# Three pairs per chunk split by ScalarE and an accumulating DMA, half tiles stacked, rings of two

## The diff under test

Segment strings now hold 7 F, 7 P, 7 D and 3 A pairs per chunk (before: 8 F, 9 P, 7 D). Of the F pairs one has a single tile, before and after. For an A pair ScalarE writes the high part and, in a second instruction, its negative into loA; GpSimd then issues a DMA that adds the product zA to it. The half-filled last tile of layers 1 and 2 (pair slot 9, kind D now, F before) is loaded twice, onto both halves of the partitions: its high part lies in the lower half, its low part in the upper, and TensorE takes both in two matmuls. Ids are loaded into a buffer of their own and copied by GpSimd. The ring of zP and that of hiP go from three to two. The first load of rot is cut in two. The orders of TensorE, ScalarE and GpSimd work are new.

```diff
 VECTOR = {
     "0": "PFPF",
-    "H": "DPlDPlDFFl",
-    "1": "PDPFlFDPlDPFl",
+    "H": "DAlDPlFDAl",
+    "1": "PDFAlPDFFlPDl",
     "T": "PDFl",
 }
 TENSOR = (
-    "0h0 top1 top2 0h1 0h3 dense 0l0 Hh0 Hh1 Hh2 Hl0 0h2 0l2 Hl2 Hh3 Hh4 Hh5 Hl1 top3 half0 Hl4 Hh6 "
-    "1h1 1h3 1h0 Hl3 1h4 1h2 1l0 1l1 1h6 1h5 half1 1l5 1l2 1h9 1h7 1l6 1l7 1h8 1l8 Th2 Th0 Tl0 Th1 "
-    "Tl1"
+    "dense 0h1 top2 0h3 0h0 top1 0h2 0l0 Hh0 0l2 Hl0 Hh1 Hh2 Hh4 Hh3 Hl2 Hl3 Hh5 Hl5 half0 Hh6 1h0 "
+    "Hl1 1h1 1h2 1l1 half1 1l0 1h4 1h5 top3 1h3 1h6 1h7 1l4 1h8 1l5 Hl6 1h9 1l9 1l3 1l8 Th1 Th2 Tl1 "
+    "Th0 Tl0"
...
-RF, RPZ, RPH, RPL, RDH, RDL = 2, 3, 3, 2, 2, 2
+RF, RPZ, RPH, RPL, RDH, RDL = 2, 2, 2, 2, 2, 2
+RA = 2
...
-AHEAD_FIELDS = 10
+FIRST_TILES = 3
+AHEAD_FIELDS = 13
...
+    2, 2, 2, 2, 0, 3, 3,
+    1, 1, 2, 3, 3, 1, 2,
+    2, 0, 0, 0, 0, 0, 3,
+    0, 1, 4, 2, 0, 0, 0,
 ]
-LATE_SLOTS, EARLY_FROM = 19, 22
+LATE_SLOTS, EARLY_FROM = 16, 18
...
+def stacked(seg, pos):
+    return LAYER[seg] > 0 and slot_of(seg, pos) == TILES // 2 - 1
...
+        zA = sb("zA", [P, RA, 2, CHUNK])
+        hiA = sb("hiA", [P, 2, CHUNK], F32R)
+        loA = sb("loA", [P, RA, 2, CHUNK], F32R)
...
-                sp.dma_start(ids_sb[:, :], ins["ids"][bass.ds(b * P, P), :]).then_inc(s_ids, 16)
+                sp.dma_start(ids_in[:, :], ins["ids"][bass.ds(b * P, P), :]).then_inc(s_ids, 16)
...
-                sp.dma_start(rot[:, :, :], x0_rows(1, col, [[PITCH, P], [SHIFTS * PITCH, TILES0], [1, CHUNK]])
-                             ).then_inc(s_rot, 16)
+                tiles = TILES0
+                if first(b) and k == 0:
+                    tiles = TILES0 - FIRST_TILES
+                    sp.dma_start(rot[:, :FIRST_TILES, :], x0_rows(1, col, [[PITCH, P], [SHIFTS * PITCH, FIRST_TILES],
+                                                                          [1, CHUNK]])).then_inc(s_rot_first, 16)
+                sp.dma_start(rot[:, TILES0 - tiles:, :], x0_rows(1 + SHIFTS * (TILES0 - tiles), col, [
+                    [PITCH, P], [SHIFTS * PITCH, tiles], [1, CHUNK]])).then_inc(s_rot, 16)
...
-                sp.dma_start(bcB[:, GROUP * q:GROUP * (q + 1), :],
-                             x0_rows(5 * (q + 2), b * BCOLS + k * CHUNK,
-                                     [[PITCH, P], [11 * PITCH, GROUP], [1, CHUNK]])).then_inc(s_bcB[q], 16)
+                row, col = 5 * (q + 2), b * BCOLS + k * CHUNK
+                tiles = GROUP if q < GROUPS_B - 1 else GROUP - 1
+                sp.dma_start(bcB[:, GROUP * q:GROUP * q + tiles, :],
+                             x0_rows(row, col, [[PITCH, P], [11 * PITCH, tiles], [1, CHUNK]])).then_inc(s_bcB[q], 16)
+                if tiles < GROUP:
+                    sp.dma_start(bcB[:, GROUP * q + tiles, :],
+                                 x0_rows(row + 11 * tiles, col, [[0, 2], [PITCH, HALF], [1, CHUNK]])
...
-            sp.wait_ge(s_early, 16 * EARLY_FIELDS)
-            sp.wait_ge(s_gather, gathered(0))
+            sp.wait_ge(s_ids_copied, 1)
             load_ids(1)
             sp.wait_ge(s_x0w[0], 16)
             load_rot(0, 0)
...
+                        if not last(b):
+                            sp.wait_ge(s_ids_copied, b + 2)
+                            load_ids(b + 2)
...
+            def low_by_dma(st, seg, i):
+                n = st.n("A", seg, i)
+                rows = P if LAYER[seg] else ROWS0
+                pool.wait_ge(s_minusA, st.count("A", n + 1))
+                pool.sem_inc(s_beginA, 1)
+                pool.dma_start(loA[:rows, n % RA, :, :], zA[:rows, n % RA, :, :], accum_op=ALU.add
+                               ).then_inc(s_loA[n % RA], 16)
...
+            def copy_ids(b):
+                pool.wait_ge(s_ids, 16 * b + 16)
+                nc.gpsimd.tensor_tensor(ids_sb[:, :], ids_in[:, :], zeros[:, :], ALU.add).then_inc(s_ids_copied, 1)
+                pool.wait_ge(s_ids_copied, b + 1)
+            copy_ids(0)
...
+                            if kind == "A" and st.has(seg):
+                                low_by_dma(st, seg, i)
...
+                elif kind == "A":
+                    act.wait_ge(s_mulA, st.count("A", n + 1))
+                    wait_count(act, s_highA, st.count("A", n))
+                    nc.scalar.activation(hiA[:rows, :, :], zA[:rows, n % RA, :, :], ACT.Copy).then_inc(s_hiA, 1)
+                    wait_count(act, s_usedA, st.count("A", n + 1 - RA))
+                    nc.scalar.activation(loA[:rows, n % RA, :, :], zA[:rows, n % RA, :, :], ACT.Copy,
+                                         scale=-1.0).then_inc(s_minusA, 1)
                 else:
...
+                elif kind == "A":
+                    wait_count(dve, s_loA[n % RA], 16 * st.count_in_slot(n))
+                    nc.vector.tensor_tensor(zA[:rows, n % RA, 0:tiles, :], x0, xk, ALU.mult).then_inc(s_mulA, 1)
...
+                if stacked(seg, PAIRS[seg].index(("D", i))):
+                    nc.vector.tensor_tensor(loD[:, n % RDL, 0, :], zD[:, 0, :],
+                                            hiD[:, n % RDH, 0, :].bitcast(F32), ALU.subtract)
+                    nc.vector.tensor_tensor(hiD[HALF:, n % RDH, 1, :], zD[HALF:, 1, :],
+                                            hiD[HALF:, n % RDH, 1, :].bitcast(F32), ALU.subtract).then_inc(s_loD, 1)
+                    return
...
+                elif kind == "A":
+                    z = hiA[:rows] if part == "h" else loA[:rows, n % RA]
+                    ready, used = (s_hiA if part == "h" else s_loA[n % RA]), s_usedA
...
+                halves = kind != "F" and stacked(seg, pos)
                 terms = [(x[:rows, weight(seg, pos, j)[1], :], z[:, j, :])
-                         for j in range(tiles_of(seg, pos)) for x in weights]
+                         for j in range(1 if halves else tiles_of(seg, pos)) for x in weights]
+                if kind == "F" and stacked(seg, pos):
+                    terms[1] = (wF[:HALF, weight(seg, pos, 1)[1], :], z[:HALF, 1, :])
+                if halves and part == "l":
+                    both = (hiP if kind == "P" else hiD)[:, n % (RPH if kind == "P" else RDH), 1, :]
+                    terms += [(x[:, weight(seg, pos, 1)[1], :], both) for x in (wL, wH)]
...
-        tiles[HALF:, TILES - 1] = 0.0
+        tiles[HALF:, TILES - 1] = tiles[:HALF, TILES - 1]
...
+    nc = bacc.Bacc("TRN2", target_bir_lowering=False, num_devices=1, dynamic_dma_scratch_size=8192)
```

More of the change, by code:

```diff
@@ L44 @@
 TENSOR = (
-    "0h0 top1 top2 0h1 0h3 dense 0l0 Hh0 Hh1 Hh2 Hl0 0h2 0l2 Hl2 Hh3 Hh4 Hh5 Hl1 top3 half0 Hl4 Hh6 "
-    "1h1 1h3 1h0 Hl3 1h4 1h2 1l0 1l1 1h6 1h5 half1 1l5 1l2 1h9 1h7 1l6 1l7 1h8 1l8 Th2 Th0 Tl0 Th1 "
-    "Tl1"
+    "dense 0h1 top2 0h3 0h0 top1 0h2 0l0 Hh0 0l2 Hl0 Hh1 Hh2 Hh4 Hh3 Hl2 Hl3 Hh5 Hl5 half0 Hh6 1h0 "
+    "Hl1 1h1 1h2 1l1 half1 1l0 1h4 1h5 top3 1h3 1h6 1h7 1l4 1h8 1l5 Hl6 1h9 1l9 1l3 1l8 Th1 Th2 Tl1 "
+    "Th0 Tl0"
 ).split()
 SCALAR_AT = {
-    "top2": ("H", 3),
[L53 to L62, removed]
+    "top3": ("T", 0),
+    "rep": ("T", 0),
+    "dense": ("H", 4),
+    "maps2": ("H", 2),
+    "maps1": ("0", 1),
+    "maps0": ("H", 4),
+    "half1": ("T", 2),
+    "embD": ("H", 5),
+    "top1": ("1", 4),
+    "half0": ("1", 2),
+    "top2": ("H", 3),
 }
@@ L66 @@
     "add01": ("H", 0),
-    "add2": ("H", 1),
+    "add2": ("1", 0),
 }
-RF, RPZ, RPH, RPL, RDH, RDL = 2, 3, 3, 2, 2, 2
+RF, RPZ, RPH, RPL, RDH, RDL = 2, 2, 2, 2, 2, 2
+RA = 2
 COPIES = 5
 EARLY_FIELDS = 32
-AHEAD_FIELDS = 10
+FIRST_TILES = 3
+AHEAD_FIELDS = 13
 WARM = 10
@@ L90 @@
 PAIRS = {seg: [(kind, KINDS[seg][:p].count(kind)) for p, kind in enumerate(KINDS[seg])] for seg in SEGMENTS}
[L91 to L94, removed]
+COUNT = {kind: {seg: KINDS[seg].count(kind) for seg in SEGMENTS} for kind in "FDPA"}
+BEFORE = {kind: {seg: sum(COUNT[kind][x] for x in SEGMENTS[:SEGMENTS.index(seg)]) for seg in SEGMENTS} for kind in "FDPA"}
+PER_STEP = {kind: sum(COUNT[kind].values()) for kind in "FDPA"}
+AHEAD = {kind: COUNT[kind]["0"] + COUNT[kind]["1"] for kind in "FDPA"}
 PARTS = [x for x in TENSOR if x[0] in LAYER]
@@ L141, in build @@
         bias, bt1, bt2, wt3 = columns[:, 0:3], columns[:, 3:7], columns[:, 7:9], columns[:, 9:11]
+        ids_in = sb("ids_in", [P, FIELDS], I32)
         ids_sb = sb("ids_sb", [P, FIELDS], I32)
+        zeros = sb("zeros", [P, FIELDS], I32)
         emb = sb("emb", [P, FIELDS, D])
@@ L185, in build @@
         s_ids = sem("s_ids_in")
+        s_ids_copied = sem("s_ids_copied")
+        s_zeros = sem("s_zeros_ready")
         s_early = sem("s_first_fields_gathered")
@@ L193, in build @@
         s_rot = sem("s_rot_in")
+        s_rot_first = sem("s_first_rot_tiles_in")
         s_rep_in = sem("s_rep_in")
@@ L200, in build @@
         s_mulD = sem("s_mulD")
+        s_mulA = sem("s_mulA")
+        s_hiA = sem("s_hiA")
+        s_minusA = sem("s_minus_hiA")
+        s_beginA = sem("s_addition_begun")
+        s_loA = [sem(f"s_loA{slot}") for slot in range(RA)]
+        s_highA = sem("s_hiA_used")
```

(82 more changed lines are left out.)

## The program it belongs to

```python
# 39 ids per row (2048 rows), tables of 16 columns; sizes 128, 128, 128
e = jnp.stack([tbl_f[ids[:, f]] for f in range(39)], axis=1)      # 2048 x 39 x 16
x0 = xk = e
for idx, (W, b) in enumerate([(w0, b0), (w1, b1), (w2, b2)]):
    z = relu(jnp.einsum('bhd,bkd,hks->bsd', x0, xk, W) + b[None, :, None])
    if idx != 2:
        xk = z[:, :64, :]
        direct.append(z[:, 64:, :])
    else:
        direct.append(z)
z = jnp.sum(jnp.concatenate(direct, axis=1), axis=-1)             # 2048 x 256
h = jnp.concatenate([z, dense_ctx], axis=1)
h = jnp.maximum(h @ W_top1 + b_top1, 0.0)
h = jnp.maximum(h @ W_top2 + b_top2, 0.0)
y = h @ W_top3
```

## Baseline

| | before |
|---|---|
| median of 3 runs | 2474.1 us |
| profiled execution, its own time | 2475.11 us |
| its span | 2473.3 us |
| TensorE (PE) busy | 2387.6 us, 97% |
| VectorE (DVE) busy | 2266.7 us, 92% |
| ScalarE (ACT) busy | 1460.1 us, 59% |
| GpSimd (POOL) busy | 2138.0 us, 86% |
| mean granted TensorE clock | 0.996 |
| DMA | 504.67 MB, mean 204 GB/s |
| chain that ended last | PE 89%, POOL 6%, issue 3% |

### Profiler output for the unedited kernel

The page is one execution under the profiler, slowest core; times in us unless marked ns, Lnnn a source line. Parts: engine busy times, 40 slices in busy tenths (PEclk is TensorE's granted clock), DMA queues, the critical chain, the costliest instruction groups (busy, mean ns, idle before and its releaser), DMA issues.

```text
span 2473.3 us, 32883 instructions
## 1 busy us (share of the span) xinstructions
PE 2387.6 (97%) x8972; PEld 1625.0 (66%) x8972; DVE 2266.7 (92%) x2004; ACT 1460.1 (59%) x1738; POOL 2138.0 (86%) x1379
## 2 busy tenths in 40 slices
PE   0899999999999999999999999999999999999999
PEld 0566666666666666666666666666666666666666
DVE  1799999999999989999998999999999999999996
ACT  1456565565656556565665656656565665656664
POOL 6789898889898888999888988898899889988864
PEclk9999999999999999999999999999999999999999
DMA  3856665675756756765665756756765666856751
GB/s 89 290 181 220 228 221 192 192 230 182 260 193 202 230 173 212 239 206 186 211 226 180 251 182 201 240 178 223 236 197 191 211 224 190 264 172 200 241 177 38
DMA packets 277470, 504.67 MB, mean 204 GB/s; under 512 B 24736, under 2 KB 35504, under 8 KB 277184
## 3 DMA queue, kind: packets, MB, share of 16 engines
q1 hardware_dynamic: 256960, 499.02, 61.5%
q0 software_dynamic: 20480, 5.28, 1.9%
HBM read 478.66 MB, written 25.57 MB: 204 GB/s over the span
## 4 chain that ended last, share of the span: by engine, by line
PE 89%; POOL 6%; issue 3%; DMA 1%; DVE 1%; ACT 0%; POOLq 0%; SPq 0%; ACTq 0%
PE acc L829 85%; POOL emb L466 3%; POOL loP L476 3%; PE misc L869 1%; PE misc L877 1%; PE misc L870 1%; PE misc L838 1%; PE misc L884 0%; DMA rot<-x_scratch 0%; DVE zP L744 0%; DMA x_scratch<-x0T 0%; ACT hiD L590 0%; DVE zD L748 0%; DVE loD L756 0%; DMA emb<-in_tbl,ids_sb 0%
## 5 line engine op out<-in xcount | busy, mean ns | idle before, releaser
L476 POOL TENSOR_TENSOR loP<-zP,hiP 128x1024 fp32r<-128x1024 f32 (+1 forms) x576 | 1375.5, 2399 | 132.6 <-PE acc L829 95.3
L829 PE MATMUL acc<-zF,wF 128*128 128x512 f32 (+2 forms) x1920 | 902.6, 595 | 0.0
L585 ACT ACTIVATE hiP<-zP 128x1024 fp32r<-128x1024 f32 (+1 forms) x576 | 609.5, 1058 | 347.7 <-DVE zP L744 236.0
L590 ACT ACTIVATE hiD<-zD 128x1024 fp32r<-128x1024 f32 x448 | 460.0, 1027 | 535.0 <-DVE zD L748 319.2
L466 POOL DMA_INDIRECT emb<-in_tbl,ids_sb x640 | 608.8, 951 | 177.5 <-issue 148.7
L756 DVE TENSOR_TENSOR loD<-zD,hiD 128x1024 fp32r<-128x1024 f32 x448 | 547.8, 1223 | 74.7 <-ACT hiD L590 68.9
L829 PEld LDWEIGHTS acc<-zF,wF 128*128 128x128 f32 (+2 forms) x1920 | 361.6, 190 | 285.3 <-issue 247.8
L829 PE MATMUL acc<-hiP,wL 128*128 128x512 f32 (+1 forms) x1152 | 529.7, 460 | 3.5 <-ACT hiP L585 3.5
L829 PE MATMUL acc<-hiP,wH 128*128 128x512 f32 (+1 forms) x1152 | 453.9, 394 | 0.0
L829 PE MATMUL acc<-loP,wH 128*128 128x512 f32 (+1 forms) x1152 | 407.3, 435 | 13.0 <-POOL loP L476 12.7
L829 PE MATMUL acc<-hiD,wL 128*128 128x512 f32 x896 | 405.0, 452 | 4.4 <-ACT hiD L590 4.4
(11 more groups left out here) (73 smaller groups left out, 2141.7 us busy)
## 6 DMA issues: line engine op xcount, KB each, us to landing
bcB<-x_scratch SPq DMA_DIRECT2D x192, 1024.0 KB, 5.4
bcA<-x_scratch SPq DMA_DIRECT2D x128, 1024.0 KB
rot<-x_scratch SPq DMA_DIRECT2D x64, 1792.0 KB
x_scratch<-x0T SPq DMA_DIRECT2D x64, 390.0 KB
rep<-x_scratch SPq DMA_DIRECT2D x192, 78.0 KB
emb<-in_tbl,ids_sb POOLq DMA_INDIRECT x640, 2.4
bcA<-in_w_rows SPq DMA_DIRECT2D x2, 1280.0 KB, 9.0
wt<-in_W_top SPq DMA_DIRECT2D x2, 512.0 KB, 11.1
```

The costliest lines, as they stand in the source:

```text
L476: nc.gpsimd.tensor_tensor(loP[:rows, n % RPL, :, :], zP[:rows, n % RPZ, :, :], hiP[:rows, n % RPH, :, :].bitcast(F32), ALU.subtract).then_ ...
L585: nc.scalar.activation(hiP[:rows, n % RPH, :, :], zP[:rows, n % RPZ, :, :], ACT.Copy).then_inc(s_hiP, 1)
L590: nc.scalar.activation(hiD[:rows, n % RDH, :, :], zD[:rows, :, :], ACT.Copy).then_inc(s_hiD, 1)
L829: mm = nc.tensor.matmul(acc[:, layer, :], w, x, start=begin and t == 0, stop=end and t == len(terms) - 1)
```

## Forecast, written ahead of the run

The prediction took TensorE to bound the kernel: -0.80 us per chunk over 64 chunks is -51 us, giving 2423 us; 11 us given back for VectorE makes 2434 us, range 2412 to 2500 us.

## Measured

The kernel now needs 7.1% more time.

The changed kernel takes 2647.99 us, the median of 4 runs (2647.73 to 2652.0), against 2474.22 us beside it: 1.0709 times the time before, 95% interval [1.0695, 1.0723]. It is slower by 174 us, where 40 us less were forecast.

What follows compares the result with a forecast made beforehand.

Steps and rivals of the forecast that it cites:

- TensorE bounds the kernel.: In a stretch of 152.9 us TensorE is busy throughout at full granted clock, VectorE close behind at 146.4 us.
- the sum: TensorE's matmul time per chunk: -1.72 us and +0.92 us give -0.80 us, over 64 chunks -51 us, so 2423 us.
- Two F tiles go, four float32r matmuls come, -51 us.: On TensorE, per chunk: F tiles save 1.72 us, added matmuls cost 0.92 us; over 64 chunks -51 us.
- I give back 11 us: Allowance because VectorE keeps 35.4 us per chunk while the layers' matmuls fall to 34.2 us; raises the forecast to 2434 us.
- VectorE's own work: VectorE was taken to keep its 35.4 us per chunk, 2266.7 us over 64 chunks.
- The rival, late low parts of the A pairs: TensorE waits for A pairs' low parts, half a microsecond for each of 192: 96 us, 2519 us; chance of slower 0.26.
- the 5.4 us assumed: Time assumed for the A pair's accumulating transfer, taken from a 1 MB transfer; part of 8.9 us before its low matmuls.

## Looking back

### Why the prediction was wrong

The forecast was 2434 us, between 2412 and 2500; measured were 2648 us, 174 us more than the 2474 us before. The main cause of the slowdown is one new load together with the traffic of the additions, the accumulating DMAs that finish the low parts of the A pairs. The changed kernel loads the stacked tile of 256 KB with a DMA whose source begins with a dimension of two. The same bytes loaded as two DMAs of 64 partitions took the time from 2648.0 to 2545.6 us, and so did cutting the additions to a sixteenth of their bytes with that load left as it was (2546.2 us). Those 102 us are 59% of the 174 us; what holds the other 73 us is open. The trace shows the load in flight for 16 us, when loads of 1 MB land in 5.3 us, and rot, issued behind it, for 18.5 us against 12.5 us with the load in two DMAs; TensorE's part of the chain of waits fell from 89% to 2%.

Point by point:

- "TensorE bounds the kernel." True before (busy for 0.995 of the stretch from 400 to 2400 us), and false after (0.936). The whole sum was done on an engine that the change takes off the path. This is the step that failed: the sum had no term for the new load of the stacked tile, neither for its shape nor for what comes late behind it. That it runs on two DMA engines is read from the trace: after the loads of a chunk the busy share of the 16 engines stays at 0.13, which is two engines, for 4 us in which rot and an addition are still in flight, and exactly two packets are in flight for 7.8% of the time, against 0.8% before and 0.8% with the load in two DMAs. By a rule of the Trainium skill ("DMA: Bandwidth & Descriptors", Why a DMA increments its semaphore by 16 and not by 1) a DMA uses the largest number of engines up to 16 that divides the slowest dimension of both sides, two here. The 0.13, the 16 us of the load, and the 102 us that another shape gave back, agree with it. An estimate from the shares of the queues gives the two engines 38.6 us of work per chunk, of a chunk of 39.8 us.
- "Two F tiles go, four float32r matmuls come, -51 us." The counts are right: 1920 instructions on zF became 1664, four fewer per chunk, and 8972 in all stayed. The gain isn't seen in TensorE's busy time, which is 2387.6 us before, 2408.6 us after and 2377.9 us with the load in two DMAs. That figure is modelled and the granted clock differs (0.996, 0.985 and 0.996), so it doesn't tell what the matmuls themselves gave back.
- "I give back 11 us" for VectorE, which would bound the kernel more often. This was far too little, and the sum had no term at all for the rings of two and the new order of work. With the load in two DMAs and the additions' bytes cut the kernel takes 2545.5 us, 122 us over the 2423 us of the sum; the runs don't say which of these takes how much. No single engine bounds it then: with only the load in two DMAs, VectorE has 24% of the chain that ended last, issue 23%, TensorE 22%, GpSimd 17%. VectorE's own work didn't stay either, as had been assumed: two of its low parts became two instructions each, and it was busy for 24 us more.
- The rival, late low parts of the A pairs. The transfer took 8.2 us, more than the 5.4 us assumed, but TensorE waited only 22 us for it (6.4 us before a matmul and 15.8 before a weight load). With the load in two DMAs these waits were 61.5 us (27.3 and 34.2), and with the bytes of the additions cut as well they were all but gone, yet nothing was gained (2545.45 after 2545.56 us). The additions did harm through the loads; their own late results cost nothing that these runs can see.

What holds the remaining 73 us over the kernel before, in spite of 51 us less on TensorE by the sum, is not settled. Shown is what it isn't alone: not DMA, as the load in two DMAs and the additions' bytes cut together left 2545.5 us; not VectorE's wait of 111 us in front of the stacked pair's low part, which shrank to 41 us with one product moved ahead of it while the time stayed at 2546.2 us; not GpSimd, which lost 608 us of work with the gathers left out and gave 20 us. But once that product was moved GpSimd's part of the chain rose from 17% to 37%, and less work on GpSimd was tried only where VectorE still had its wait. So two limits side by side, each hiding the other, stay possible and untested. Rings of two may well have a part: in the kernel before they cost 357 us, and in a variant of the new order, with one P pair turned into F, a third buffer of hiP gave back 21 us. A third buffer in the changed kernel itself wasn't tried: its 28 P pairs per block don't fit a ring of three. That the rest comes from hand-offs between engines without buffers to absorb them is argued from the chain, not shown.

The stacked load costs time in another way too. Put alone into the kernel before, without any addition, it made it 60 us slower (2532.5 us). There the load of ids landed in 8.2 us in place of 4.8, and GpSimd waited 76.5 us for it in all, where it waited 15.9 us before; these 60.6 us match the loss, though no run took this wait away alone. The changed kernel loads ids a block ahead and has no such wait.

### What to carry to other kernels

When a change rewrites a DMA's access pattern, look at the first dimension of both sides, not only at the bytes: a copy dimension of two in front made 256 KB slower than 1 MB, and two DMAs over partitions mended it. A mean DMA share of 0.82 hid two full engines; a tail at 0.13 behind a burst of loads gave them away. When the bounding engine has a neighbour at 95%, count what the neighbour's slack allows before counting what the move gives, and don't shorten rings in the same change without a term for it. A wait that goes without the time moving was not the limit alone: take waits away on the chip, and two at once where another grows in its place, before believing in one.

### What the runs showed of the hardware

- The 256 KB load whose source begins with a dimension of two ran on two of the 16 DMA engines: the busy share behind a burst of loads stayed at 0.13, and exactly two packets were in flight for 7.8% of the time, against 0.8% with the same bytes in two DMAs of 64 partitions.
- An accumulating transfer from SBUF to SBUF took about 1.6 times as much DMA engine time per byte as the loads: the software queue's share rose by 19.2% of the span (21.1%, less the 1.9% of before) for 100.6 MB more, while 499.0 MB of loads have 58.6%.
- A small load (19.5 KB of ids) behind the stacked load in the same queue landed in 13.9 us in the changed kernel, in 10.1 us with the additions' bytes cut, in 5.8 us with the stacked load in two DMAs, and in 4.5 us with both.
- Rings of three for zP and hiP cut to two, in a kernel with TensorE busy for 97% and an order of work made for three, cost 14.5% of its time.
